# Third experts: sorted rows without padding, 39 units of block and expert with mask columns, and the bias added per token

### What is the reference?

```python
def _L2_ffn_ref(x, W1, b1, W2, b2):
    TOP_K = 2
    x_flat = x.reshape(-1, d)
    h = jnp.mod(x_flat[:, :TOP_K].sum(axis=1).astype(jnp.int32), E)
    sel = jnp.stack([h, jnp.mod(h + 1, E)], axis=1)
    def step(acc, params):
        e, W1e, b1e, W2e, b2e = params
        w = jnp.any(sel == e, axis=1).astype(x.dtype) / TOP_K
        y = jnp.maximum(x_flat @ W1e + b1e, 0.0) @ W2e + b2e
        return (acc + w[:, None] * y, None)
    ...
x = x + _L2_ffn_ref(_layernorm(x, axis=-1), L2_ffn_W1, L2_ffn_b1, L2_ffn_W2, L2_ffn_b2)
```

### Which lines change?

The rows of the third experts are sorted by h without padding, so there are 16 blocks of 128 rows. Every block is computed with the h of its first row and the next expert (32 units), and for each h from 1 to 7 one unit more is computed, for the block in which h begins and with expert h+1 (7 units). A mask column per unit holds for each row how often the unit's result counts for it, and the result is multiplied by it as it is added. The blank rows for this buffer are no longer written. The bias rows of the two experts of each token are added to X by a one-hot product on TensorE. The filler products of f1 that followed the sums of bias rows on GpSimd are replaced by more of them after another signal.

```diff
-NZERO = 3
+NZERO = 2
-NBLK = (T * P + E * (P - 1)) // P
+NEXT = E - 1
+NU2 = NEXT + 2 * T
...
         # sync
-            sp.dma_start(rows2.rearrange("(k p) d -> p k d", p=P), blank[:, :, :]).then_inc(sem("zeroed"), 16)
...
         # gpsimd
-            for e in range(E):
-                pool.tensor_tensor(b2pair[:, e, :], b2pair[:, e, :], b2pair[:, e + 1, :] if e + 1 < E else b2first[:, :],
-                                   ALU.add).then_inc(sem("b2p"), 1)
...
+            def first2(n, e):
+                if n >= 2:
+                    pool.wait_ge(*at("f2_up", n - 1))
+                pool.tensor_tensor(wsel1[:, n % 2, :], w1_l2[:, e, :], one_bc, ALU.mult).then_inc(sem("f2_w1"), 1)
+
+            for n in range(NEXT):
+                first2(n, (n + 2) % E)
+            pool.wait_ge(*at("tabi", 1))
+            for k in range(T + 2):
+                if k < T:
+                    for a in range(2):
+                        first2(NEXT + 2 * k + a, pool.value_load(tabi[0:1, k, a:a + 1], min_val=0, max_val=E - 1))
                 if k >= 2:
-                    pool.wait_ge(*at("f2_y", 2 * (k - 1)))
+                    pool.wait_ge(*at("f2_y", NEXT + 2 * (k - 1)))
                     returned("f2", k - 2, srt2, res2, outs2)
...
         # tensor
+                for n in range(NEXT):
+                    up(n, n % 2, begun[n], n < 2)
+                    if n:
+                        down(n - 1, (n - 1) % 2, n < 3)
+                with pe.Fori(0, T) as k:
+                    up(2 * k + NEXT, 1, k)
+                    down(2 * k + NEXT - 1, 0)
+                    up(2 * k + NEXT + 1, 0, k)
+                    down(2 * k + NEXT, 1)
+                down(NU2 - 1, 0)
-            for name, n, count in [("f1_idx", 3, 8), ("f1_idx", 4, 8), ("f1_gap", 1, 16)] + [
-                    ("b2p", e, 5) for e in range(1, E + 1)]:
+            for name, n, count in [("f1_idx", 3, 8), ("f1_idx", 4, 8), ("f1_gap", 1, 50)]:
...
             rank("f2")
-            turn_rows("f2", srt2, NBLK)
+            pe.wait_ge(*at("f2_pre", 1))
+            for g in range(G):
+                for j in range(J):
+                    i = pe.transpose(b4(g if g < 3 else 5)[0:E, j, :], oh[:, 0, J * g + j, :], ident[:, :])
+                i.then_inc(sem("f2_ot"), 1)
+            pe.wait_ge(*at("f2_b2", 1))
+            for g in range(G):
+                pe.wait_ge(*at("f2_ote", g + 1))
+                for j in range(J):
+                    i = mm(b4(g if g < 3 else 5)[:, j, :], ohT[:, (J * g + j) * P:(J * g + j + 1) * P], b2a[:, :])
+                i.then_inc(sem("f2_bm"), 1)
+            pe.wait_ge(*at("exti", 1))
+            begun = [pe.value_load(exti[0:1, n:n + 1], min_val=0, max_val=T - 1) for n in range(NEXT)]
+            turn_rows("f2", srt2, T)
...
         # vector
-            c(dve.tensor_tensor(cmp[:, :, 0:T], bc3(tot[:, :], [P, E, T], 2), bc3(thr[:, :], [P, E, T], 1), ALU.is_gt))
-            c(dve.tensor_reduce(nblk[:, 0, :], cmp[:, :, 0:T], AXX, ALU.add))
-            c(dve.tensor_tensor(cmp[:, :, 0:E], lowE[:, :, :], bc3(nblk[:, 0, :], [P, E, E], 1), ALU.mult))
-            c(dve.tensor_reduce(nblk[:, 1, :], cmp[:, :, 0:E], AXX, ALU.add))
-            c(dve.tensor_tensor(nblk[:, 2, :], nblk[:, 1, :], nblk[:, 0, :], ALU.add))
-            c(dve.tensor_scalar(nblk[:, 1, :], nblk[:, 1, :], float(P), None, ALU.mult))
+            c(dve.tensor_tensor(cmp[:, :, 0:E], lowE[:, :, :], bc3(tot[:, :], [P, E, E], 1), ALU.mult))
+            c(dve.tensor_reduce(beg[:, 0, :], cmp[:, :, 0:E], AXX, ALU.add))
             # then the indices, as before; behind them some 30 steps for the tables of units and the masks, and
+            c(dve.memset(res2[:, :, :], 0.0))
+            for g in range(G):
+                dve.wait_ge(*at("f2_bm", g + 1))
+                dve.scalar_tensor_tensor(grp(X[:, :, :], g), b4(g if g < 3 else 5), 0.5, grp(X[:, :, :], g),
+                                         ALU.mult, ALU.add).then_inc(sem("f2_bx"), 1)
...
-                    copy_at(res2[:, k, :], b2pair[:, e, :], 0.5).then_inc(sem("f2_bi"), 1)
...
-                dve.tensor_tensor(res2[:, k, :], bank[4 + a][:, 0:D], res2[:, k, :], ALU.add
-                                  ).then_inc(sem("f2_y"), 1)
+            def result2(n, s, k, mask):
+                dve.wait_ge(*at("f2_dn", n + 1))
+                wait_for(dve, "f2_y", n)
+                dve.scalar_tensor_tensor(res2[:, k, :], bank[4 + s][:, 0:D], mask, res2[:, k, :],
+                                         ALU.mult, ALU.add).then_inc(sem("f2_y"), 1)
```

More of the change, by code:

```diff
@@ L79 @@
             "cs": [("f0", 1), ("f3", 2)], "ct": [("f0", 2), ("f3", 3)], "cte": [("f0", 2), ("f3", 3)],
[L80 to L88, removed]
+            "dn": [("f0", E * G), ("f1", E), ("f2", NU2), ("f3", NU)],
+            "up": [("f0", E * G), ("f1", 2 * E), ("f2", NU2), ("f3", NU)],
+            "h": [("f1", 2 * E), ("f2", NU2)]}
+SIGNALS |= {k: [("f1", E), ("f2", NU2)] for k in ("w1", "w2")}
+SIGNALS |= {"y": [("f1", E), ("f2", NU2)]}
+SIGNALS |= {"yst": [("f1", 16 * T), ("f2", 16 * T)], "put": [("f1", 16 * T), ("f2", 16 * T)]}
 SIGNALS |= {f"got{g}": [("f1", 16), ("f2", 16)] for g in range(G)}
 SIGNALS |= {"idx": [("f1", G), ("f2", 1)], "rk": [("f1", G), ("f2", 1)], "pre": [("f1", G), ("f2", 1)],
-            "bt": [("f1", 4), ("f2", 6)], "bte": [("f1", 4), ("f2", 6)],
+            "bt": [("f1", 4), ("f2", 4)], "bte": [("f1", 4), ("f2", 4)],
             "add": [("f1", G), ("f2", G)]}
-SIGNALS |= {f"xs{k}": [("f1", 16), ("f2", 16)] if k < T // 4 else [("f2", 16)] for k in range(-(-NBLK // 4))}
+SIGNALS |= {f"xs{k}": [("f1", 16), ("f2", 16)] for k in range(T // 4)}
 FROM_ONE = ["h", "out"]
@@ L212, in build @@
         w3r = prbf[:, 3712:4096].rearrange("p (a n) -> p a n", a=3)
-        blank = R1[:, B * HM + 2048:B * HM + 2048 + NBLK * DW].rearrange("p (k n) -> p k n", k=NBLK)
+        blank = R1[:, B * HM + 2048:B * HM + 2048 + T * DW].rearrange("p (k n) -> p k n", k=T)
         csB = prbf[:, 3200:3200 + B * P].rearrange("p (b n) -> p b n", b=B)
@@ L228, in build @@
         res1 = R2[:, 5568:5568 + T * D].rearrange("p (k n) -> p k n", k=T)
-        srt2 = R3[:, 0:NBLK * DW].rearrange("p (k n) -> p k n", k=NBLK)
-        res2 = R3[:, NBLK * DW:NBLK * (DW + D)].rearrange("p (k n) -> p k n", k=NBLK)
-        srtT = prbf[:, 0:NBLK * P]
+        srt2 = R3[:, 0:T * DW].rearrange("p (k n) -> p k n", k=T)
+        res2 = R3[:, T * DW:T * (DW + D)].rearrange("p (k n) -> p k n", k=T)
+        srtT = prbf[:, 0:T * P]
         hid1 = prbf[:, 2048:2048 + 2 * FC * 256].rearrange("p (a c n) -> p a c n", a=2, c=FC)
-        hid2 = prbf[:, NBLK * P:NBLK * P + 2 * FC * P].rearrange("p (a c n) -> p a c n", a=2, c=FC)
+        hid2 = prbf[:, T * P:T * P + 2 * FC * P].rearrange("p (a c n) -> p a c n", a=2, c=FC)
+        ohT = prbf[0:E, T * P:2 * T * P]
         back = prbf[:, 0:T * D].rearrange("p (t n) -> p t n", t=T)
@@ L257, in build @@
         wsel2 = m2T[:, :, :].rearrange("p (a c) n -> p a c n", a=2)
-        b2pair = R2[:, 7616:7616 + E * D].rearrange("p (e n) -> p e n", e=E)
+        b2a, b2b = R2[0:E, 7616:7616 + D], R2[0:E, 7616 + D:7616 + 2 * D]
         m1br = sb("m1br", [E, 2 * P], BF16)
@@ L298, in build @@
         pre = sb("pre", [P, 2, E + T, E])
-        blkc = sb("blkc", [P, NBLK, E])
+        blkc = sb("blkc", [P, T, E])
         tot = sb("tot", [P, E])
-        nblk = sb("nblk", [P, 3, E])
+        beg = sb("beg", [P, 3, E])
         cmp = sb("cmp", [P, E, T])
@@ L305, in build @@
         lowE = sb("lowE", [P, E, E])
-        tab = sb("tab", [P, 2, NBLK])
-        tabi = sb("tabi", [P, NBLK, 2], I32)
+        tab = sb("tab", [P, 4, T])
+        ext = sb("ext", [P, 8, NEXT])
+        masks = sb("masks", [P, NU2])
+        tabi = sb("tabi", [P, T, 2], I32)
+        exti = sb("exti", [P, NEXT], I32)
         idx = sb("idx", [P, T], I32)
@@ L314, in build @@
         sel = sb("sel", [C3, E, P], BF16)
-        b2first = sb("b2first", [P, D])
         i32 = sb("i32", [P, 32], I32)
@@ L319, in build @@
         outs1 = nc.dram_tensor("outs1", [2 * T * P, D], F32, kind="Internal").ap()
-        rows2 = nc.dram_tensor("rows2", [NBLK * P, DW], F32, kind="Internal").ap()
-        outs2 = nc.dram_tensor("outs2", [(T + NBLK) * P, D], F32, kind="Internal").ap()
+        rows2 = nc.dram_tensor("rows2", [T * P, DW], F32, kind="Internal").ap()
+        outs2 = nc.dram_tensor("outs2", [T * P, D], F32, kind="Internal").ap()
         vwd = nc.dram_tensor("vwd", [B, HM, D], F32, kind="Internal").ap()
@@ L414, in _ @@
             sp.wait_ge(*at("a1_de", G))
-            sp.dma_start(b2pair, A["L2_ffn_b2"].rearrange("(a e) d -> a e d", a=1).partition_broadcast(P)
-                         ).then_inc(sem("ld_b2"), 16)
+            sp.dma_start(b2a[:, :], A["L2_ffn_b2"]).then_inc(sem("ld_b2"), 16)
+            sp.dma_start(b2b[0:E - 1, :], A["L2_ffn_b2"][1:E, :]).then_inc(sem("ld_b2"), 16)
```

(150 more changed lines are left out.)

5 lines of the change are left out of this document (removed).

### Where does the old version spend its time?

How to read it: one execution, slowest core, us unless ns; L and a number is a source line. 1 busy time by engine, 2 the same in 40 slices (tenths; PEclk the granted TensorE clock), 3 DMA queues, 4 the chain that set the end, 5 groups by cost and what they waited for, 6 DMA issues and landing times.

```text
span 759.6 us, 11737 instructions
## 1 busy us (share of the span) xinstructions
PE 585.5 (77%) x3611; PEld 402.8 (53%) x3611; DVE 425.7 (56%) x1177; ACT 281.1 (37%) x620; POOL 221.7 (29%) x226
## 2 busy tenths in 40 slices
PE   7826999952999669888699571069999277999997
PEld 5723777841455432333449441059999154555554
DVE  3216899966688762557712188105555666564443
ACT  6623454434566413333013220036666062322111
POOL 8101445332000040212543431728888200000000
PEclk9958999995699967889699855559999697999999
DMA  7859000024000000000520200130000200000000
GB/s 230 203 163 321 25 1 0 0 102 121 1 1 0 1 0 1 1 2 8 150 78 22 85 6 0 53 85 18 17 21 17 63 1 1 1 14 1 15 14 15
DMA packets 45762, 35.31 MB, mean 46 GB/s; under 512 B 4295, under 2 KB 39467, under 8 KB 45723
## 3 DMA queue, kind: packets, MB, share of 16 engines
q1 hardware_dynamic: 43451, 30.09, 14.0%
q0 software_dynamic: 2272, 4.72, 1.9%
HBM read 22.83 MB, written 11.97 MB: 46 GB/s over the span
## 4 chain that ended last, share of the span: by engine, by line
PE 66%; DVE 13%; ACT 7%; issue 4%; DMA 4%; SPq 3%; POOL 3%; POOLq 0%; ACTq 0%; DVEq 0%
PE bank L632 61%; PE bank L752 2%; POOL rows L540 2%; DVE st L1630 2%; SPq L396 1%; ACT R L1302 1%; DVE xr L1647 1%; DMA vwd<-R 1%; PE bank L730 1%; DVE work L1724 1%; DVE R L1889 1%; ACT work L1426 1%; DMA work<-outs 1%; DVE mv L1637 1%; DMA R<-rows 1%
## 5 line engine op out<-in xcount | busy, mean ns | idle before, releaser
L632 PE MATMUL bank<-m2T,work 128*128 128x128 f32 x752 | 102.5, 282 | 5.7 <-ACT accb L1473 4.6
L632 PEld LDWEIGHTS bank<-m2T,work 128*128 128x128 f32 x752 | 92.6, 194 | 13.6 <-issue 7.0
L632 PEld LDWEIGHTS bank<-R,work 128*128 128x128 f32 (+1 forms) x736 | 82.3, 184 | 18.6 <-issue 14.1
L632 PE MATMUL bank<-R,work 128*128 128x128 f32 (+2 forms) x736 | 89.0, 281 | 2.6 <-DVE X L1734 2.1
L632 PE MATMUL bank<-work,R 103*32 103x512 f32 (+1 forms) x320 | 84.3, 599 | 0.9 <-issue 0.9
L489 POOL TENSOR_TENSOR rstd<-ve,nhalf 128x4 f32<-128x4 f32 x28 | 29.3, 1063 | 176.1 <-DVE ve L1640 176.1
L1625 DVE TENSOR_SCALAR m2T<-R 128x512 f32 (+1 forms) x54 | 34.3, 636 | 81.8 <-PE bank L632 80.4
L632 PE MATMUL bank<-work,m1T 128*128 (+2 forms) x432 | 65.3, 296 | 1.3 <-ACT work L1493 1.3
L1540 ACT ACTIVATE work<-bank,b1T 128x128 f32<-128x128 f32 x184 | 52.6, 369 | 31.2 <-PE bank L632 31.2
L632 PEld LDWEIGHTS bank<-work,m1T 128*128 128x128 f32 x432 | 57.9, 197 | 3.2 <-ACT work L1493 1.9
L632 PE MATMUL bank<-R,grpque 32*128 32x308 f32 (+3 forms) x224 | 53.3, 496 | 8.2 <-ACT grpque L1368 4.0
(11 more groups left out here) (326 smaller groups left out, 968.0 us busy)
## 6 DMA issues: line engine op xcount, KB each, us to landing
R<-in_L_ffn_W SPq DMA_DIRECT2D x2, 2048.0 KB, 8.9
vwd<-R SPq DMA_DIRECT2D x4, 616.0 KB
R<-rows SPq DMA_DIRECT2D x9, 264.0 KB, 3.9
R<-vwd SPq DMA_DIRECT2D x4, 576.0 KB, 5.6
work<-outs SPq DMA_DIRECT2D x8, 256.0 KB, 3.9
R<-in_L_ffn_w SPq DMA_DIRECT2D x3, 512.0 KB
rows<-R SPq DMA_DIRECT2D x1, 1518.0 KB, 13.2
rows<-R SPq DMA_DIRECT2D x1, 1056.0 KB, 6.4
```

The lines of the kernel that those rows point to most:

```text
L632: return pe.matmul(o, l, r, start=start, stop=stop)
```

### How fast was the old version?

| | |
|---|---|
| Median of 3 runs | 761.2 us (760.01 to 761.37) |
| Profiled execution | 761.36 us, span 759.6 us |
| PE busy | 585.5 us (77%) |
| DVE / ACT / POOL busy | 425.7 / 281.1 / 221.7 us |
| Chain that ended last | PE 66%, DVE 13%, ACT 7%, DMA 4%, SPq 3% |
| Granted TensorE clock, 475 to 494 us, 540 to 585 us | 0.50, 1.00 |
| DMA issues at the start | rows 1056 KB, outs 1024 KB, rows 1518 KB, vwd 4 x 616 KB |

### Faster or slower?

Faster: a run takes 3.1% less time than it did.

The changed kernel took 739.4 us (median of 4 runs, 731.2 to 741.95) against 761.29 us of the kernel before beside it; the ratio estimated from all executions is 0.969, with a 95% interval of 0.9605 to 0.9775. In a second measurement it took 738.92 us (4 runs) against 758.55 us (13 runs): 0.9743, 0.9661 to 0.9826. So the medians put it 19.6 to 21.9 us lower. The profiled execution took 737.02 us.

What follows compares the result with a forecast made beforehand. Bounds: TensorE in the third experts and the DMA queue during the preparation at the start. 12.8 + 1.7 + 1.0 + 6.7 + 1.4 = 23.6 us, less half a microsecond for waits, gave 738.1 us, range 733 to 744 us.

Steps and rivals of the forecast that it cites:

- Seven units of 1.83 us, 12.8 us: Third experts, bound by TensorE: 39 units of block and expert in place of 46, at 1.83 us each, save 12.8 us.
- That the mask and the register-addressed columns would not slow a unit: Third experts' loop: scaling by a mask column replaces an addition and the bias copy goes; the pace stays 1.83 us.
- The rival by which a unit would grow to 2.5 us: Third experts: register addressing on VectorE and GpSimd's little slack stretch units, 763.5 us; chance of slower by over 0.2%: 0.02.
- That the new tables, one-hot transposes and bias additions cost nothing: Before the third experts: some 13 us of new steps fall while GpSimd sends rows and TensorE idles; counted as nothing.
- The half microsecond that the forecast set aside for new waits: Whole kernel: half a microsecond taken off the summed gain for the new waits.
- The start, 6.7 us by the share of bytes: Preparation's DMA queue: dropping the 1518 KB zero write, 25% of 6062 KB, saves 6.7 us; lower bound 3.7 us.
- Seven transposes fewer, 1.7 us: Ahead of the third experts' units: seven slow-clock row transposes of 0.24 us each go, saving 1.7 us.
- Four index steps fewer, 1.0 us: Before the scatter indices: four small VectorE steps go, saving about 1 us.
- six fillers fewer, 1.4 us: Second experts: 66 filler products in place of 72, back to back into the row transposes, at 0.24 us: 1.4 us.

### Why was the prediction right, and where its terms were off?

**The outcome.** The change made the kernel 19.6 us faster in one measurement (738.92 against 758.55 us) and 21.9 us in another (739.4 against 761.29 us). The forecast was 738.1 us, 23.1 us less than the 761.2 us known then. The main cause is the number of units of block and expert in the third experts (f2): 39 in place of 46, at TensorE's pace, 12.4 us. Second comes the write of 1518 KB of blank rows that no longer stands ahead of the first attention's value stores: about 5 us at the start of the kernel.

**Seven units of 1.83 us, 12.8 us: right.** With the seven additional units computed twice, so that the changed kernel had 46 units again, the stretch from the first product to the last result took 84.92 us. It took 84.97 us in the kernel before and 72.6 us in the mean of six profiles with 39 units. That kernel took 748.65 to 750.13 us in all, by the two medians of its ten executions, which is 9.7 to 11.2 us over the changed kernel beside it. The profile of the kernel before had said this: TensorE ended 61% of the chain on one line, and it was busy for 84.4 of the 85.3 us of the experts. The 1.83 us hold the slow clock of the first two units; at the 1.79 us of the units behind them, seven are 12.5 us.

**That the mask and the register-addressed columns would not slow a unit: right.** Two units take 3.58 us in both kernels. VectorE's result with a mask takes 0.35 us in place of 0.29 us, behind a copy that TensorE does not wait for. The rival by which a unit would grow to 2.5 us and the kernel take 763.5 us (its own terms give 763.4 us) is refuted by this pace.

**That the new tables, one-hot transposes and bias additions cost nothing: right.** VectorE had finished them and the first weights at 476.8 us, and the rows came at 488.4 us. Without the bias work the first product came no earlier after the indices: 29.7 us against 28.9 and 29.6 us. The half microsecond that the forecast set aside for new waits shows nowhere either: from the indices to the first transpose it is 24.64 us in the kernel before and in the first profile after.

**The start, 6.7 us by the share of bytes: right in kind, too large.** Measured, the eviction that waits for the value stores begins at 46.5 us without the write, 51.7 us with it and 56.5 us with two of them, so 5 us each. The share of bytes (a quarter of the 26.7 us from the first of these issues to the eviction) priced every byte at the mean rate of that stretch, 6062 KB (of 1024 bytes) in 26.7 us or 232 GB/s, and the stretch also holds the start of the transfers. While blank rows moved, the DMA engines moved more: 301 GB/s from 28 to 38 us with the write put back, and 277 GB/s from 34 to 42 us with two writes, against 235 and 237 GB/s later in these runs, with the value stores alone. An estimate from these rates is 5.2 to 5.6 us for 1518 KB. Part of the time set free is also taken by another wait: of SyncE's time at the value stores the profile puts 6.3 us (4.6 us in the second profile of the changed kernel) down to ScalarE, which evicts the values, against 0.7 us in the kernel before. The Trainium skill ("DMA: Bandwidth & Descriptors", Queues, rings and completion order) states that each DMA engine takes the descriptors of a queue's ring in order; the steps of 5 us agree, as a write whose rows are needed only in f2 delays the stores issued behind it. The runs do not separate SyncE's issue of a write (3.6 to 5.6 us) from its transfer. Put back alone, the write cost 3.0 us of the whole kernel's median, within the spread, and 3.0 us between the two profiles, where the eviction was 3.5 us later.

**Seven transposes fewer, 1.7 us: too small.** From the first transpose to the first product it is 4.3 to 5.1 us, 4.8 us in the mean, against 7.3 us before: 2.5 us. The term counted the transposes alone. In the kernel before TensorE also stood 1.11 us between the second and third groups of rows, waiting for a load; in the changed kernel's profiles that wait was 0.40 us or less.

**Four index steps fewer, 1.0 us, and six fillers fewer, 1.4 us: right.** From the rank product's results to the indices it is 1.88 us (461.85 to 463.73 us) against 2.93 us (470.80 to 473.73 us), 1.05 us less. From the loads of f1's rows to their first transpose it is 7.06 to 7.14 us against 8.35 us in four of the seven changed profiles, 1.2 to 1.3 us less. In the other three it was 5.7 to 5.9 us: there the same 66 fillers took 15.8 to 16.0 us in place of 16.9 to 17.1 us.

The measured terms add up to 12.4 + 5.2 + 2.5 + 1.05 + 1.25 = 22.4 us against 23.6 us forecast. What is left between 22.4 us and the 19.6 to 21.9 us of the medians is below the spread of either kernel: 731 to 742 us and 751 to 764 us. That the forecast lies 0.8 and 1.3 us from the two medians is in part luck: the start was 1.5 us too large, the transposes 0.8 us too small, and single executions of one kernel differ by over 10 us. The first profile had seemed to lose 2.3 us between f2 and the first additions of the fourth attention (a3); the same kernel, run again, did not.

### What carries over to other kernels?

Where one engine's work fills a stretch, its count times its pace is the price, and here the new work on engines that waited anyway was free: look at the pace of one round in both kernels before believing either. Look at what stands ahead of a transfer that somebody waits for; a write that is itself needed only hundreds of us later cost 5 us here by its place ahead of those stores. Price it at the rate that the queue has while such bytes move, not at the mean of a stretch. And when a profile of one execution shows a loss of 2 us in a stretch that the change did not touch, run the same kernel again before you explain it.

### What did the runs show of the hardware?

The same code of a2 ran at either clock in two executions of almost the same kernel. First the timeline of the changed kernel run again, then that of the changed kernel without the bias work of f2 (which comes later than these rows), both at the transposes and products of a2's token groups:

```profile
439.38 1.11 PE L1121 MATMUL bank<-ident,xr 128*128 128x128 f32 x4
440.28 1.91 PE L630 MATMUL bank<-w3T,xnT 128*128 128x128 f32 x8
442.12 2.07 PE L630 MATMUL bank<-rowc,onesr 1*128 1x512 f32 x2
444.13 1.11 PE L1121 MATMUL bank<-ident,xr 128*128 128x128 f32 x4
445.03 1.91 PE L630 MATMUL bank<-w3T,xnT 128*128 128x128 f32 x8
```

```profile
439.71 1.91 PE L630 MATMUL bank<-w3T,xnT 128*128 128x128 f32 x8
...
442.68 0.66 PE L1121 MATMUL bank<-ident,xr 128*128 128x128 f32 x4
443.17 1.06 PE L630 MATMUL bank<-w3T,xnT 128*128 128x128 f32 x8
```

Eight products took 1.91 us all through in the one; in the other they took 1.91 us at 439.71 us and 1.06 us from 443.17 us on. In the first, TensorE had idled 12.97 us, then worked for 17.14 of the 17.18 us from 436.23 us on, and the granted clock stood at 0.50 (1.2 GHz) to the end of that work. In the second it had idled 12.81 us, worked for 5.87 of 5.90 us at 0.50, and had a granted clock of 0.99 (2.4 GHz nearly throughout) in the 6.15 us behind. Between the first products shown the second kernel leads by 0.57 us (439.71 against 440.28 us), at the first rank product of f2 by 3.67 us (460.92 against 464.59 us): 3.1 us in 21 us. In between TensorE's work took 8.00 us in place of 13.13 us, and of the 5.1 us that this gave, 2.0 us went into a longer wait for VectorE ahead of the rank product (13.21 against 11.18 us).

The Trainium skill ("TensorE: Matmul & The Clock Gate", What's actually happening) says that how much work runs at 1.2 GHz differs from run to run of one kernel; the traces agree. TensorE idles in several places of this kernel, as in the 11.18 us ahead of the rank product of f2 and the 16.01 us ahead of its rows, and its executions spread by some 10 us: 731.2 us at a mean granted clock of 0.877, 741.8 us at 0.851.
